# New queue sequences for a one-core macaron block, with eight more keep-busy products and two loads on ScalarE's queue

## The edit

All five lists are written anew; the stages are the same but for `warm`, `table` and which engine does some of the small ones. TensorE's list had `warm 5` and `warm 4`; it now has `warm 5`, `warm 4`, `warm 3`, `warm 2` and `warm 3`, the last just ahead of `kz 2`, the third unit's keys. ScalarE's list has 15 `table` stages where it had 17. The loads of the quantised weight and of its bias leave SyncE's list and are issued by ScalarE ahead of everything else it does.

```diff
@@ -102,75 +102,75 @@
 
 STAGES = {
     "sync": stages(
-        "x 0, weight, x 1, x 2, x 3, x 4, offset, wload wv, x 5, small, wload wq, wload wg, wload wl, wload wk, "
-        "wload w1, wload w2, load 0 0, load 0 2, load 0 4, load 0 6, load 0 1, load 0 3, wload wo, load 0 5, load "
-        "0 7, load 1 0, load 1 2, load 1 4, load 1 6, load 1 1, load 1 3, load 1 5, load 1 7, load 2 0, load 2 2, "
...
+        "x 0, x 1, x 2, wload wv, x 3, x 5, x 4, small, wload wg, wload wk, wload w2, wload wq, wload wl, wload "
+        "wo, load 0 0, load 0 2, load 0 4, load 0 6, load 0 1, load 0 3, load 0 5, load 0 7, load 1 0, load 1 2, "
+        "load 1 4, load 1 6, load 1 1, load 1 3, load 1 5, load 1 7, load 2 0, load 2 2, load 2 4, load 2 6, load "
+        "2 1, wload w3, load 2 3, wload w1, load 2 5, load 2 7, load 3 0, load 3 2, load 3 4, load 3 6, load 3 1, "
...
     "gpsimd": stages(
-        "xv 1 0, xv 1 1, xp 1 0, xs 1 0, bias, xv 1 2, xp 1 1, xv 1 3, xs 1 1, xb 0, xb 1, nbz, xb 2, xp 1 2, xv "
-        "1 4, xp 1 3, xv 1 5, xs 1 2, xp 1 4, rho 0, xs 1 3, xs 1 4, wvc, xb 3, xb 4, xb 5, nm 1, nm 2, xp 1 5, "
-        "xs 1 5, rho 1, rho 2, gl 0, kv 0 0, kv 0 2, kv 0 4, kv 0 6, kv 0 1, kv 0 3, kv 0 5, kv 0 7, nm 3, gl 1, "
...
+        "xv 1 0, xp 1 0, bias, xv 1 1, xb 0, xb 1, xs 1 0, xp 1 1, xb 2, xs 1 1, xv 1 2, xv 1 3, xv 1 4, nbz, xp "
+        "1 2, wvc, xp 1 3, xs 1 2, xb 3, xb 4, xs 1 3, xv 1 5, xp 1 4, xp 1 5, xs 1 4, xb 5, nrs 1, rho 0, rho 1, "
+        "nm 1, nm 2, gl 0, xs 1 5, kv 0 0, kv 0 2, kv 0 4, kv 0 6, kv 0 1, kv 0 3, kv 0 5, nm 3, gl 1, kv 0 7, kv "
+        "1 0, kv 1 2, kv 1 4, kv 1 6, kv 1 1, kv 1 3, kv 1 5, kv 1 7, gl 2, kv 2 0, kv 2 2, kv 2 4, kv 2 6, mrs "
...
     "scalar": stages(
-        "cen 1 0, cen 1 1, wround, round 1 0, cen 1 2, wqT, xqT 1 0, ws, cen 1 3, kg1T, cen 1 4, round 1 1, round "
-        "1 2, nrs 0, cen 1 5, xqT 1 1, xqT 1 2, gw, xnT 1 0, round 1 3, round 1 4, zrelu 0, xqT 1 3, k 0, zabs 0, "
-        "v 0, xqT 1 4, zexp 0, round 1 5, nrs 1, nrs 2, xqT 1 5, zln 0, norm1 1, norm1 2, xnT 1 1, a 0, xnT 1 2, "
-        "v 1, perm, zabs 1, nrs 3, zexp 1, zrelu 1, nrs 4, k 1, k 2, zrelu 2, zln 1, zabs 2, zexp 2, norm1 3, zln "
-        "2, a 1, v 2, table silu, xnT 1 3, g 0, osq 0, g 1, g 2, table exp, rln 0, xnT 1 4, rstd 0, a 2, table "
-        "silu, g 3, g 4, table exp, sq 0, zrelu 3, zabs 3, osq 1, norm2 0, zexp 3, k 3, v 3, zln 3, xnT 2 0, rln "
-        "1, rstd 1, table silu, silu 0 0, table exp, a 3, sq 1, table silu, silu 0 1, silu 0 2, zabs 4, table "
-        "exp, k 4, zexp 4, norm2 1, zrelu 4, zln 4, osq 2, v 4, xnT 2 1, a 4, xnT 1 5, rln 2, rstd 2, table silu, "
-        "silu 1 0, silu 1 1, sq 2, silu 1 2, norm2 2, k 5, zabs 5, xnT 2 2, zrelu 5, v 5, table exp, zexp 5, zln "
-        "5, table silu, silu 2 0, silu 2 1, table exp, cen 2 0, osq 3, rln 3, a 5, rstd 3, table silu, silu 2 2, "
-        "table exp, osq 4, sq 3, mrs 3, rln 4, norm2 3, rstd 4, table silu, xnT 2 3, silu 3 0, silu 3 1, sq 4, "
-        "cen 2 1, g 5, table exp, osq 5, rln 5, norm2 4, rstd 5, sq 5, table silu, silu 3 2, silu 4 0, xqT 2 0, "
-        "norm2 5, silu 4 1, silu 4 2, xnT 2 5, cen 2 3, silu 5 0, silu 5 1, silu 5 2, round 2 3, round 2 4, cen 2 "
-        "5, xqT 2 3, xqT 2 4, round 2 5, xqT 2 5"),
+        "cen 1 0, cen 1 1, wround, round 1 0, wqT, cen 1 2, xqT 1 0, ws, kg1T, cen 1 3, cen 1 4, round 1 1, round "
+        "1 2, nrs 0, xqT 1 1, cen 1 5, xqT 1 2, gw, xnT 1 0, round 1 3, round 1 4, zabs 0, zrelu 0, k 0, xqT 1 3, "
+        "xqT 1 4, v 0, zexp 0, round 1 5, nrs 2, zln 0, xqT 1 5, norm1 1, norm1 2, xnT 1 1, a 0, perm, xnT 1 2, v "
+        "1, nrs 3, zabs 1, zexp 1, zln 1, nrs 4, k 1, zrelu 1, zabs 2, zexp 2, k 2, norm1 3, a 1, zrelu 2, v 2, "
+        "zln 2, table silu, g 0, osq 0, xnT 1 3, g 1, table exp, rln 0, rstd 0, xnT 1 4, a 2, table silu, g 2, g "
+        "3, g 4, table exp, sq 0, v 3, norm2 0, osq 1, xnT 2 0, zrelu 3, zabs 3, rln 1, k 3, rstd 1, table silu, "
+        "silu 0 0, silu 0 1, silu 0 2, table exp, zexp 3, zabs 4, zrelu 4, zexp 4, zln 3, zln 4, k 4, sq 1, mrs "
+        "1, a 3, norm2 1, v 4, osq 2, xnT 2 1, a 4, rln 2, rstd 2, xnT 1 5, table silu, silu 1 0, silu 1 1, sq 2, "
+        "silu 1 2, norm2 2, table exp, xnT 2 2, zabs 5, zrelu 5, v 5, k 5, zexp 5, zln 5, table silu, silu 2 0, "
+        "silu 2 1, osq 3, table exp, rln 3, a 5, rstd 3, table silu, silu 2 2, table exp, osq 4, sq 3, rln 4, "
+        "norm2 3, rstd 4, table silu, xnT 2 3, g 5, sq 4, silu 3 0, cen 2 0, cen 2 1, osq 5, silu 3 1, table exp, "
+        "norm2 4, rln 5, rstd 5, table silu, sq 5, silu 3 2, silu 4 0, norm2 5, round 2 0, silu 4 1, xqT 2 0, "
+        "silu 4 2, silu 5 0, silu 5 1, cen 2 4, silu 5 2, round 2 2, round 2 3, round 2 4, xqT 2 3, cen 2 5, xqT "
+        "2 4, round 2 5, xqT 2 5"),
     "tensor": stages(
-        "wquant, wsum, xqT 1 0, gate1T, ffn 1 0, warm 5, xqT 1 1, xqT 1 2, gatew, xnT 1 0, ffn 1 1, ffn 1 2, kz "
-        "0, xqT 1 3, v 0, xqT 1 4, ffn 1 3, q 0, ffn 1 4, xqT 1 5, warm 4, ffn 1 5, xnT 1 1, xnT 1 2, v 1, kz 1, "
-        "kz 2, v 2, q 1, g 0, g 1, xnT 1 3, sum 0 0, sum 0 1, g 2, xnT 1 4, var 0, q 2, g 3, g 4, wo 0, kz 3, sum "
...
+        "wquant, wsum, xqT 1 0, gate1T, ffn 1 0, warm 5, xqT 1 1, xqT 1 2, gatew, ffn 1 1, xnT 1 0, ffn 1 2, kz "
+        "0, xqT 1 3, xqT 1 4, v 0, ffn 1 3, ffn 1 4, warm 4, xqT 1 5, warm 3, warm 2, ffn 1 5, xnT 1 1, q 0, xnT "
+        "1 2, v 1, kz 1, warm 3, kz 2, v 2, q 1, xnT 1 3, g 0, g 1, sum 0 0, sum 0 1, q 2, var 0, xnT 1 4, g 2, g "
+        "3, g 4, wo 0, v 3, sum 1 0, sum 1 1, kz 3, xnT 2 0, var 1, q 3, upa 0 0, upa 0 1, upb 0 0, upb 0 1, wo "
...
     "vector": stages(
-        "pick, heads, spread, bns 0 0, bna 0 0, first, wmax, bns 0 1, wscale, bna 0 1, amax 1 0, winv, bns 0 2, "
-        "rec 1 0, bns 0 3, inv 1 0, bna 0 2, bns 0 4, amax 1 1, bna 0 3, bna 0 4, bns 0 5, amax 1 2, rec 1 1, "
-        "vsum, scale 1 0, inv 1 1, rec 1 2, ffn 1 0, inv 1 2, bns 1 0, bna 0 5, bna 1 0, nvar 0, amax 1 3, amax 1 "
...
+        "heads, pick, spread, bns 0 0, bna 0 0, wmax, bns 0 1, wscale, bna 0 1, amax 1 0, winv, first, rec 1 0, "
+        "inv 1 0, bns 0 2, bna 0 2, vsum, amax 1 1, bns 0 3, bns 0 4, bna 0 3, bna 0 4, rec 1 1, vneg, amax 1 2, "
+        "scale 1 0, inv 1 1, rec 1 2, ffn 1 0, inv 1 2, bns 1 0, bns 0 5, bna 1 0, bna 0 5, nvar 0, amax 1 3, "
...
@@ -477,10 +477,6 @@
                         sync.dma_start(w2[:, 0:FULL, :], W2[0:FULL * P, :].rearrange("(n p) c -> p n c", p=P)
                                        ).then_inc(loaded[name], 16)
                         sync.dma_start(w2[LAST:P, FULL, :], W2[FULL * P:HID, :]).then_inc(loaded[name], 16)
-                elif s[0] == "weight":
-                    sync.dma_start(w_in[:, :, :], ffn_weight.rearrange("(j p) c -> p j c", p=P)).then_inc(w_loaded, 16)
-                elif s[0] == "offset":
-                    sync.dma_start(half_bias[:, :], ffn_bias.unsqueeze(0).broadcast_to([P, D])).then_inc(bias_loaded, 16)
                 elif s[0] == "small":
                     sync.dma_start(kg1[:, :, :], Wkg1.rearrange("(k p) n -> p k n", p=P)).then_inc(kg_loaded, 16)
                     sync.dma_start(kg2[:, :], Wkg2).then_inc(kg_loaded, 16)
@@ -639,6 +635,8 @@
 
         @block.scalar
         def _(act):
+            act.dma_start(w_in[:, :, :], ffn_weight.rearrange("(j p) c -> p j c", p=P)).then_inc(w_loaded, 16)
+            act.dma_start(half_bias[:, :], ffn_bias.unsqueeze(0).broadcast_to([P, D])).then_inc(bias_loaded, 16)
             act.preload_act_table_set(TABLES["exp"])
             act.wait_ge(const_step, 7)
             act.activation(ident16[:, :], ident[:, :], ACT.Copy).then_inc(ident16_ready, 1)
```

## The computation

```python
x = x + 0.5 * ffn(layernorm(x), weight, bias)     # x and weight rounded to int8 scales, y = acc * xs * ws + bias
x = x + attn(layernorm(x), Wq, Wk, Wkg1, Wkg2, bkg2, Wv, Wg, bg, Wo, ln1_w, ln2_w, W1, W3, W2)
x = x + 0.5 * ffn(layernorm(x), weight, bias)

# attn, for each head (key width 8, value width 16), over the 512 tokens in turn:
gk = log_sigmoid(xn @ Wkg1 @ Wkg2 + bkg2) / 16
S  = S * exp(gk_t)[..., None] + k_t[..., None] * v_t[..., None, :]
o_t = einsum('bhk,bhkd->bhd', q_t, S)
x  = x + (silu(g) * normalise(o)) @ Wo
x  = x + silu(rmsnorm(x) @ W1) * (rmsnorm(x) @ W3) @ W2
```

## Where the time went without the edit

| | |
|---|---|
| time, median of 3 runs | 144.09 us (142.75 to 144.32) |
| time of the profiled execution | 143.67 us |
| its span in the profile | 141.9 us |
| TensorE (PE) busy | 124.8 us, 88% |
| VectorE (DVE) busy | 121.6 us, 86% |
| ScalarE (ACT) busy | 92.7 us, 65% |
| GpSimd (POOL) busy | 85.2 us, 60% |
| mean granted TensorE clock | 0.989 |

### Profiler output for the unedited kernel

The page is one execution under the profiler, slowest core; times in us unless marked ns, Lnnn a source line. Parts: engine busy times, 40 slices in busy tenths (PEclk is TensorE's granted clock), DMA queues, the critical chain, the costliest instruction groups (busy, mean ns, idle before and its releaser), DMA issues. The chain is left out here.

```text
span 141.9 us, 2883 instructions
## 1 busy us (share of the span) xinstructions
PE 124.8 (88%) x820; PEld 100.7 (71%) x821; DVE 121.6 (86%) x298; ACT 92.7 (65%) x223; POOL 85.2 (60%) x154
## 2 busy tenths in 40 slices
PE   0087997999899989999999999999999999999840
PEld 0032784995796878779997768879868889998620
DVE  4699599999999999999999899998985194858993
ACT  4588879879999985688349942968192604432550
POOL 4369996999995778899299569210403200094090
PEclk9999999999999999999999999999999999999995
DMA  4868806767989499308401640000000000000124
GB/s 120 254 138 251 296 4 145 196 168 181 221 186 258 129 221 260 91 2 200 94 0 39 168 96 2 0 7 0 0 0 0 0 0 5 0 0 0 58 87 158
DMA packets 14032, 14.31 MB, mean 101 GB/s; under 512 B 2928, under 2 KB 11456, under 8 KB 14016
## 3 DMA queue, kind: packets, MB, share of 16 engines
q1 hardware_dynamic: 14016, 14.12, 38.0%
HBM read 4.68 MB, written 1.05 MB: 40 GB/s over the span
## 5 line engine op out<-in xcount | busy, mean ns | idle before, releaser
L604 POOL TENSOR_TENSOR kv<-kv,k_sb 128x256 f32<-128x256 f32 (+1 forms) x48 | 42.3, 915 | 2.0 <-DMA kv<-v_sb 2.0
L850 PE MATMUL bank<-xT,w 128*128 128x128 f32 (+1 forms) x240 | 39.2, 313 | 0.0
L850 PEld LDWEIGHTS bank<-xT,w 128*128 128x128 f32 x240 | 34.3, 191 | 4.7 <-issue 2.1
L654 ACT ACT_TABLE_LOAD x17 | 21.8, 1283 | 0.3
L1228 DVE TENSOR_TENSOR_SCAN kv<-bank,kv 128x256 f32<-128x256 f32 x32 | 21.3, 716 | 0.4 <-POOL kv L604 0.3
L1233 DVE TENSOR_TENSOR_SCAN kv<-bank,kv 128x256 f32<-128x256 f32 x32 | 20.7, 702 | 0.1
L1030 PE MATMUL bank<-w,hid 128*128 128x256 f32 x80 | 20.1, 382 | 0.0
L1255 DVE TENSOR_TENSOR qs<-kv,bank 128x1024 f32<-128x1024 f32 x16 | 19.0, 1213 | 0.8 <-PE bank L970 0.7
L557 POOL TENSOR_SCALAR var<-mv 128x1 f32<-128x1 f32 (+1 forms) x12 | 2.8, 229 | 25.0 <-DVE mv L1094 24.6
L1030 PEld LDWEIGHTS bank<-w,hid 128*128 128x128 f32 x80 | 14.0, 190 | 2.0 <-issue 0.4
L839 ACT ACTIVATE sil<-bank 128x256 f32<-128x256 f32 (+1 forms) x12 | 5.5, 456 | 12.8 <-PE bank L850 12.1
(11 more groups left out here) (126 smaller groups left out, 253.0 us busy)
## 6 DMA issues: line engine op xcount, KB each, us to landing
kv<-v_sb SPq DMA_DIRECT2D x32, 128.0 KB, 2.4
kv<-v_sb SPq DMA_DIRECT2D x16, 256.0 KB, 4.3
w<-L_attn_W SPq DMA_DIRECT2D x3, 640.0 KB, 5.5
x_in<-L_attn_x SPq DMA_DIRECT2D x4, 128.0 KB, 3.6
x_in<-L_attn_x SPq DMA_DIRECT2D x2, 256.0 KB, 4.5
out<-x_in SPq DMA_DIRECT2D x4, 128.0 KB, 2.1
out<-x_in SPq DMA_DIRECT2D x2, 256.0 KB, 2.4
w_in<-L_ffn_weight SPq DMA_DIRECT2D x1, 256.0 KB, 3.0
```

The lines of the kernel that those rows point to most:

```text
L604: pool.tensor_tensor(slot, slot, keys, ALU.mult).then_inc(kv_ready, 1)
L654: act.preload_act_table_set(TABLES[s[1]])
L850: mm = pe.matmul(dst, weights[k], xT[:, k, tokens(u)], start=(k == 0), stop=(k == KC - 1))
```

## On the chip

The edit saved 1.2% of the run time.

The changed kernel takes 141.88 us (median of 6 runs, 140.9 to 142.4) against 144.17 us (142.75 to 145.38); the ratio is 0.9884, with a 95% interval of 0.9842 to 0.9925. Run again unchanged it took 141.87 us (141.03 to 142.8), at 0.9819 (0.9756 to 0.9882) of the kernel before on that chip. The profiled execution takes 141.72 us, 139.9 us of it in the span.

A forecast was written before the change was run, and what follows sets the result against it. It took the kernel as bound by a front chained through all engines, then full VectorE, ScalarE and later TensorE; -0.5 - 1.5 + 1.0 = -1.0 us gave 143.0 us, within 140.4 to 145.9.

The forecast's parts named there:

- Weight's load earlier: On SyncE the weight's load no longer stands behind the first input tile; about 0.5 us of VectorE's 0.72 us wait goes.
- Two table loads fewer: ScalarE loses two of 17 table loads at 1.283 us each, 2.6 us in all; 1.5 us counted, over the units' normalisations.
- Eight more keep-busy products: On TensorE, 2.2 us more at 0.27 us each; with 1.08 us free from 20 to 25 us, about 1.0 us lost.
- The way to the slower side: `q 0` behind nine keep-busy products delays first decay factor, first scan 2 us later: 146.1 us; slower by over 1%: 0.24.

The follow-up runs named there:

- early products: Products of the identity, result not read, while TensorE waits for its first work: 46 added to the old kernel, ratio 0.9937; 36 to the changed kernel, ratio 0.9875.

## Afterwards

### Why the prediction came out right in sign, and short in size

The forecast was 143.0 us, a gain of 1.0 us; the medians give 2.3 us, and the ratio 1.2% (0.75 to 1.6%), some 1.7 us. The main cause of the measured gain is a shorter front. The first decay factors start at 23.95 us instead of 25.54, the first scan at 25.39 instead of 26.82, and as VectorE and TensorE have next to no idle time behind it, the lead of 1.43 us is carried to the end, where it is 2.05 us. A difference made in the front does pass through: with the two loads put back on SyncE the first scan came 2.38 us later than in the changed kernel, and the end 2.34 us later.

Both the order and TensorE's rate make the lead, and the profiles part them at ScalarE's exponential, three steps ahead of the factors. The order gives what is won behind it: from there to the factors it takes 4.37 to 4.39 us in all four profiles with the old lists in the front and 3.60 or 3.61 us in all seven with the new ones, 0.77 to 0.79 us less, wherever TensorE's rate doubles. The other 0.80 us, by which the exponential itself starts earlier (20.35 us instead of 21.15), goes with the moment at which TensorE's products halve, 12.8 us instead of 19.2. Keep-busy products alone move it in either order: without the first five of the changed kernel the rate doubled at 18.5 us and the exponential came at 21.00 us; with three more in a pause of the old kernel the rate doubled at 15.4 us and the exponential came at 20.29 us. In time the rate's part is shown for the new order: without the five the kernel took 143.0 us, a ratio of 0.9929 (0.9877 to 0.9981), about half of the gain. In the old order the earlier rate gave no time: 144.69 us, a ratio of 1.0019 (0.9976 to 1.0062).

The forecast's frame held: a front that is a chain, and full engines behind it, where only waits of the front can be won. Its terms were these.

- Weight's load earlier, -0.5 us: wrong as a term. VectorE's maximum over the weight starts at 4.24 us, not 4.19, since the input tile ahead of it on VectorE came later too (its statistics at 3.59 us, not 2.78). But the new order depends on the move. With both loads back on SyncE the changed kernel took 145.95 us, a ratio of 1.0104 (1.0013 to 1.0196) to the old one: a small load behind them was issued at 5.26 us instead of 4.11, TensorE got its data 0.93 us later, and the schedule ended 2.3 us later. In the kernel before, with the same loads ahead of it, TensorE had that data as early as in the changed kernel (9.77 and 9.86 us).
- Two table loads fewer, -1.5 us: mis-sized. ScalarE's table loads fell from 21.8 to 19.2 us as counted, but the whole stretch from the first scan to the end became shorter by only 0.62 us, with the new order of that stretch in it, and no run takes the two apart. In two other profiles with the new lists, with early products and without the first five, that stretch took 114.26 and 113.03 us instead of 112.28, with GpSimd waiting 1.8 and 0.9 us for the third unit's loads between 40 and 56 us.
- Eight more keep-busy products, +1.0 us: not borne out. Without them the kernel took 142.05 us, a ratio of 0.9858 (0.9785 to 0.9932) beside 0.9884, and its profile shows no time won where they stood. They fill time in which TensorE waited: from 20 to 25 us it is busy for 5.00 us with them and for 4.33 us without. They are also cheaper than forecast: they start 0.21 us apart, so eight are 1.7 us and not 2.2. That they buy nothing, as the forecast had it, agrees with this run.
- The way to the slower side, the query behind nine products: the query did start late, at 23.02 us against 21.40, but it was done at 23.6 us, before ScalarE came to the first decay factors. The mechanism was there, and off the path.
- What made the gain had no term. The forecast read the granted clock of 1.00 between 20 and 25 us, rightly, as the full rate, and did not ask for the rate ahead of it. There the granted clock reads 1.00 as well while the products take twice as long (1.22 and 0.71 us for the same four); the durations of like rows at 14 and 25 us would have shown the slow rate up to 19.2 us in the profile before. Nor did it price the order of the front, though the logarithm stood 1.63 us behind its exponential, and the sum on GpSimd 1.97 us behind its input; they are 1.03 and 0.57 us now.

That the sum of -1.0 us came near the measured gain is in part luck: none of its three terms was found at its size.

Open: what in the new lists brings the rate up at 12 to 13 us. Profiles with longer pauses of TensorE have it later: with one of 1.58 us from 11.4 us on it doubles at 18.5 us, with one of 1.95 us from 8.8 us on at 22.1 us. Filling the old kernel's pause of 0.82 us brought it to 15.4 us. But a profile with the changed kernel's list of TensorE up to 24 us had pauses of 1.21 and 0.47 us and doubled at 21.7, where the changed kernel has 0.78 and 0.61 us. That the moment is partly a draw of each execution is not excluded. Open, too, is why the early rate gave no time in the old order; in the one profile of that run a small operation of VectorE was held for 4.63 us ahead of the first scan.

### What to carry to other kernels

Where the middle is full, price the front by the chain to the first step of the recurrence, engine by engine: what stands in a list between an input's end and the stage that needs it. Judge TensorE's rate by the durations of like products along the trace: in these profiles the granted clock reads 1.00 until the rate first rises, whatever the rate. And when a load changes queue, price what stands behind it on either queue in the new order, not the load alone.

### What the runs showed of the hardware

- Twice an operation of VectorE ended only when an unbroken run of GpSimd's products did: one that takes 0.15 us elsewhere lasted 4.63 us and ended 0.03 us after the last of eight products, and one that takes 0.4 us elsewhere lasted 10.33 us and ended 0.15 us after the last product. The Trainium skill, in "SBUF — State Buffer", section "Who interferes with whom", says that `tensor_scalar`, which both operations are, can run in a mode in which VectorE and GpSimd need the same pair of ports, and that whoever issues first has the pair for the whole instruction while the other blocks. That one of the two stands still agrees with these rows; the length does not, as the hold lasted through several instructions of GpSimd. In which mode the operations ran no row shows.
- TensorE's rate, once high, did not always stay so. In the old order with early products it was low again after 1.47 us without work, and fell a second time at 17.3 us, though TensorE had worked without a pause of over 0.2 us since 15.2 us; rows of four products took 0.71 us at 15.54 us and 1.22 us at 17.48 us. In the changed kernel it stayed high over a pause of 1.11 us at 17.2 us.
